# Value products spread through the first maxima, a weight load one slot ahead, and another order and split of the last chunk

## The chip, the cores and the metric

The kernel runs on one core of a Trainium2 chip. The metric is the device time of one execution in microseconds (us); the kernel before was timed three times. Its engines are PE (TensorE, matrix products and transposes), DVE (VectorE), ACT (ScalarE), POOL (GpSimd) and SP (SyncE, which here only issues DMAs). Each works through a program of its own, in order, and waits on semaphores.

## The reference

One transformer layer on x of 4096 tokens x 256 channels, in float32:

```
n  = layernorm(x)
q  = n @ q_w.T + q_b                                  4096 tokens
xd = depthwise conv(n, 3 taps, stride 2) + conv_b     2048 tokens
k, v = xd @ k_w.T + k_b, xd @ v_w.T + v_b
a  = softmax(q k^T / 4) v       16 heads of width 16, 4096 x 2048 scores each
x  = x + a @ out_w.T + out_b
m  = layernorm(x)
h  = bitlinear(m, w_fc) + gate * (m @ v.T @ fast_b.T @ u.T)     hidden 1024
x  = x + bitlinear(relu(h)^2, w_proj)
```

`bitlinear` takes a scale from the mean absolute value of each row of the weight, and sets each weight to -1, 0 or 1 times that scale.

## The kernel before

**Attention.** Queries stand in 8 chunks of 512 tokens. Each chunk has four head groups of four heads, so there are 32 blocks (b). A block runs over 16 key tiles (kt) of 128 keys: 512 steps. In a step PE computes four score tiles (`score_tile`, L466), ACT takes their exponential (L1038) into a ring of eight buffers, and PE multiplies the tiles of the step before with the values (`times_v`, L485), two pieces of 256 columns in most steps and all 512 at once in the first and last step of a block.

**Maxima.** The exponential needs each query's maximum beforehand. PE computes those scores once more with queries on the output partitions (`max_scores`, L445). Two products of 512 keys fill one of two double banks (`wide`), which is a unit; DVE reduces it (`reduce_max`, L770). Unit n may be written only when DVE has reduced unit n-2. A block has 32 units, two in each step, and they run about a block and a quarter ahead. DVE then combines the four partial maxima (`combine_max`, L778), POOL splits them into two parts (`split_max`, L1233 and L1236), PE turns them (`place_max`, L456), ACT copies them to `mrows` and SP sends them as two additional rows of the queries. The first `score_tile` of the block waits for that.

**Prologue.** Four slices of 1024 tokens are normalised, transposed, convolved and turned into keys and values. The value products (`values_of`, L411) are two calls per slice; each has four float32 products, which the trace shows as eight matmuls. ACT copies the bank, POOL adds the bias (`add_value_bias`, L1225). The 32 units of block 0 and six of block 1 belong to the prologue too: PE's list has a call of `max_scores` for two units (`early + 4` counts half units) after most steps of the preparation.

**Weights.** The ternary weights are made in blocks 0 to 3, in 24 slots at kt 0, 3, 5, 8, 11 and 14 of each block. Slots 2 to 9 are the eight row tiles of w_fc. Slots 10 to 16 and 17 to 23 are the two row tiles of w_proj. In the first slot of the seven SP issues the load (L1459), DVE waits for it and computes the scale (`scales`, L795 to L801) and POOL makes the first half of the row ternary (L1240 to L1248, with `scaled` false); POOL makes the second half in the fourth. In the fourth and the seventh slot PE transposes (L521). Within a step each engine does its attention work first, then the slot.

**Chunks.** When a chunk's four groups are done, its output projection, second norm and feed-forward network are put into slots of the next four blocks. The last chunk has no attention beside it and runs as a tail: turn `attn`, `project` (PE L543, DVE add L841, statistics L716 and L720) for both halves of 256 tokens, `norm` on POOL (four small operations, L1178 to L1184), `normalise_late` on DVE (L871), `turn_x2` on PE (L529), the rounded part on ACT (L1085) and the rest on DVE (L878), then the hidden tiles f = 0 to 7. A hidden tile is six matmuls (`widen`, L565), Relu on ACT (L1099), a square, its rounded copy and the rest after rounding, and four matmuls (`narrow`, L574). PE does narrow(f-3) behind widen(f). Before the change DVE does all three elementwise operations of tiles 0, 2, 3, 5 and 7 (L888, L890, L892) and POOL those of tiles 1, 4 and 6 (L1311, L1313, L1315). The end is ACT's scaling (L1105), a transpose back (L586), an add (L855) and the store.

The order of the work is written out by hand in each engine's function; the tables `segments` and `USE` give the slots and the banks.

## Time and profile before

| | us |
|---|---|
| median of 3 runs (lowest, highest) | 1713.96 (1713.62, 1719.68) |
| profiled execution | 1714.91 |
| its span, first to last instruction | 1713.1 |

| engine | busy us | share of the span |
|---|---|---|
| PE | 1647.3 | 96% |
| DVE | 1360.0 | 79% |
| ACT | 1265.8 | 74% |
| POOL | 393.3 | 23% |

Busy time is the union of an engine's instructions. The mean granted clock of PE was 0.986 of full speed: 2.4 GHz, except in stretches at 1.2 GHz. A timeline row gives the start in us from the start of the span, the duration from the first to the last of the merged instructions, the engine, the line, the operation with output and input, their number, and in brackets the engine's idle time before it with what ended it.

### The profile page before, as it was taken

What the parts mean: (1) busy time and instruction counts of PE and PEld (TensorE: products, weight loads), DVE (VectorE), ACT (ScalarE), POOL (GpSimd) and SP (SyncE); (2) the same over time, 40 slices, a digit from 0 to 9 for tenths busy, and PEclk for the clock granted to TensorE, in tenths of its full rate; (3) what the DMA queues carried; (4) which work ended last, traced back from release to release, by engine and by line L of the source; (5) the groups of instructions that cost most, each with busy time, mean ns of one, the idle gap of its engine ahead of it and who ended that gap; (6) DMA issues with size and microseconds to landing.
All of it is one profiled execution on the core that took longest, in us unless ns stands there. A gap on an engine that the chain in (4) does not pass through costs nothing. (4 is left out here: it accounts for less than half of the span.)

```text
span 1713.1 us, 35991 instructions
## 1 busy us (share of the span) xinstructions
PE 1647.3 (96%) x13330; PEld 696.8 (41%) x13330; DVE 1360.0 (79%) x1387; ACT 1265.8 (74%) x2333; POOL 393.3 (23%) x503
## 2 busy tenths in 40 slices
PE   5999999999999999999999999999999999999986
PEld 3534333344434444344434444344434444344435
DVE  7778787988789877997789887997789877997504
ACT  6457676877777777877777776877777876877781
POOL 7344313023201330023201330023201230023203
PEclk9989899999999999999999999999999999999998
DMA  6521121201001010201001010201001010200000
GB/s 185 104 56 51 50 68 38 45 2 20 2 14 32 2 20 8 39 2 20 2 14 32 2 20 2 45 2 20 2 14 32 2 20 2 45 2 2 2 25 13
DMA packets 32587, 45.29 MB, mean 26 GB/s; under 512 B 4340, under 2 KB 19076, under 8 KB 32404
## 3 DMA queue, kind: packets, MB, share of 16 engines
q1 hardware_dynamic: 32416, 43.00, 11.0%
q8 instruction: 109, 1.79, 0.5%
q14 instruction: 62, 0.51, 0.1%
HBM read 27.68 MB, written 14.68 MB: 25 GB/s over the span
## 5 line engine op out<-in xcount | busy, mean ns | idle before, releaser
L770 DVE TENSOR_REDUCE maxes<-wide 128x2 f32<-128x1024 f32 x1024 | 1236.0, 1224 | 228.3 <-PE wide L445 227.3
L1038 ACT ACTIVATE ring<-bank 128x512 f32<-128x512 f32 x2011 | 1087.8, 596 | 270.2 <-PE bank L466 187.0
L445 PE MATMUL wide<-keys,queries 48*128 48x512 f32 x2048 | 748.0, 452 | 13.4 <-DVE maxes L770 12.9
L466 PE MATMUL bank<-queries,keys 50*128 50x512 f32 x2011 | 748.5, 450 | 12.0 <-ACT ring L1038 9.3
L485 PE MATMUL bank<-ring,values 128*17 128x256 f32 (+1 forms) x7680 | 630.9, 401 | 3.5 <-ACT ring L1038 2.7
L466 PEld LDWEIGHTS bank<-queries,keys 50*128 50x128 f32 x2011 | 309.4, 186 | 473.8 <-ACT ring L1038 319.8
L445 PEld LDWEIGHTS wide<-keys,queries 48*128 48x128 f32 x2048 | 302.8, 186 | 34.0 <-issue 33.3
L485 PEld LDWEIGHTS bank<-ring,values 128*17 128x17 f32 x7680 | 127.3, 95 | 326.4 <-issue 237.1
L1233 POOL TENSOR_SCALAR mparts<-maxs 128x16 fp32r<-128x16 f32 x32 | 7.1, 221 | 499.7 <-DVE maxs L778 480.3
L1311 POOL TENSOR_TENSOR relu<-relu 128x512 f32<-128x512 f32 x56 | 58.3, 1042 | 251.2 <-ACT relu L1093 250.9
L1315 POOL TENSOR_TENSOR hidden<-relu,hidden 128x512 fp32r<-128x512 f32 x56 | 72.1, 1287 | 4.7
L574 PE MATMUL bank<-hidden,w 128*128 128x512 f32 x240 | 64.7, 408 | 0.0
L1093 ACT ACTIVATE relu<-bank 128x512 f32<-128x512 f32 x56 | 33.5, 598 | 41.3 <-PE bank L565 41.3
L1279 POOL TENSOR_TENSOR x<-x,ob_all 128x1024 f32<-128x1024 f32 x8 | 19.0, 2376 | 159.6 <-DMA x<-x 159.6
L574 PEld LDWEIGHTS bank<-hidden,w 128*128 128x128 f32 x240 | 42.9, 188 | 17.0 <-ACT ring L1038 5.0
L565 PE MATMUL bank<-xT_hi,w_hi 128*128 128x512 f32 x116 | 41.9, 442 | 0.0
L1178 POOL TENSOR_SCALAR rstd<-meanvar 128x2 f32<-128x2 f32 (+1 forms) x20 | 4.9, 244 | 153.1 <-DVE meanvar L720 149.5
L1302 POOL TENSOR_SCALAR xT_hi<-attnT 128x512 fp32r<-128x512 f32 x14 | 8.7, 620 | 132.2 <-ACT attnT L1065 132.2
L565 PE MATMUL bank<-xT_hi,w_lo 128*128 128x512 f32 x116 | 36.4, 395 | 0.0
L565 PE MATMUL bank<-xT_lo,w_hi 128*128 128x512 f32 x116 | 36.3, 393 | 0.0
L1313 POOL TENSOR_SCALAR hidden<-relu 128x512 fp32r<-128x512 f32 x56 | 34.8, 621 | 4.9
L423 PE MATMUL bank<-xnT,qw 128*128 128x512 f32 x64 | 33.4, 647 | 0.0
(146 smaller groups left out, 891.7 us busy)
## 6 DMA issues: line engine op xcount, KB each, us to landing
queries<-q_parts SPq DMA_DIRECT2D x96, 128.0 KB, 4.1
q_parts<-xT_lo SPq DMA_DIRECT2D x30, 256.0 KB, 2.0
x<-x SPq DMA_DIRECT2D x8, 512.0 KB, 5.8
out<-x SPq DMA_DIRECT2D x16, 256.0 KB, 2.2
keys<-k_parts SPq DMA_DIRECT2D x24, 128.0 KB, 4.4
ring<-x SPq DMA_DIRECT2D x2, 1024.0 KB, 6.5
x_slice<-x SPq DMA_DIRECT2D x2, 1024.0 KB, 11.2
queries<-mrows SPq DMA_DIRECT2D x128, 4.0 KB
```

The costliest lines, as they stand in the source:

```text
L423: ins = e.matmul(bank, qw[:, k, hc * P:(hc + 1) * P], xnT[:, k, 1 + c * CH:1 + (c + 1) * CH], start=(k == 0), stop=(k == KC - 1))
L445: ins = e.matmul(bank[:, half * BANK:(half + 1) * BANK], queries[rows, b % SLOTS, gp, q * P:(q + 1) * P], keys[rows, b % NG * GP + gp, at ...
L466: e.matmul(bank, keys[rows, b % NG * GP + g // 2, kt * P:(kt + 1) * P], queries[rows, b % SLOTS, g // 2, :]).then_inc(s_score, 1)
L485: ins = e.matmul(pv_bank[32 * g:32 * g + VW, cols], values[:, kt, b % NG * G + g, :], probs[(G * step + g) % RING][:, cols], start=(kt == ...
L565: ins = e.matmul(bank, w[:, k, at], xT[:, k, :], start=(n == 0 and k == 0), stop=(n == 2 and k == KC - 1))
L574: ins = e.matmul(banks[i], w2[:, f, k * P:(k + 1) * P], hidden[:, j, f, :], start=(f == 0 and j == 0), stop=(f == FT - 1 and j == HALVES - 1))
L770: e.tensor_reduce(maxes[:, b % 2, q, 2 * gp:2 * gp + 2, at], wide[n % 2][:, :].rearrange("p (j n) -> p j n", j=2), AX_X, ALU.max) \
L1038: e.activation(probs[n % RING], banks[USE["s", n][0]], ACT.Exp).then_inc(s_exp, 1)
L1093: e.activation(relu[:, :], bank, ACT.Relu).then_inc(s_emptied[i], 1)
L1311: e.tensor_tensor(buf, buf, buf, ALU.mult).then_inc(s_hidden, 1)
L1313: e.tensor_scalar(hidden[:, 0, f, :], buf, 1.0, 1.0, ALU.mult, ALU.mult).then_inc(s_hidden, 1)
L1315: e.tensor_tensor(hidden[:, 1, f, :], buf, hidden[:, 0, f, :].bitcast(F32), ALU.subtract) \
```

## The change

- PE's prologue: the two value products of slice 2 are followed by two units each, as those of slices 0 and 1 were; so are those of slice 3, behind `place_max(0)`. Before, the last four units of block 0 stood together, then both value products of slice 2, two units, `place_max(0)`, both value products of slice 3, four units. POOL adds slice 2's bias ahead of `split_max(0)`.
- w_proj: SP's load stays in the first slot of seven, DVE's scale moves to the second, POOL's two ternary halves to the second and third. PE's transposes stay in the fourth and seventh.
- Last chunk: DVE projects both halves before it normalises the first. The wait of `project` for the rows of the same chunk's first half goes.
- Hidden tiles of the last chunk: DVE squares all eight, ACT makes the rounded copy, DVE the rest. POOL does none.

```diff
-            for s in range(2):
+            for s in range(3):
                 for pair in range(2):
                     values_of(s, pair)
                     early = max_scores(early, early + 4)
-            early = max_scores(early, 2 * BLOCK_UNITS)
-            for pair in range(2):
-                values_of(2, pair)
             early = max_scores(early, early + 4)
             place_max(0)
             for pair in range(2):
                 values_of(3, pair)
+                early = max_scores(early, early + 4)
             early = max_scores(early, 2 * before_loop)
...
-                    if late_lane(f - LATE_LAG):
-                        e.wait_ge(s_hidden_dve, late_done(f - LATE_LAG))
-                    else:
-                        e.wait_ge(s_hidden, 3 * FT * LAST + late_done(f - LATE_LAG))
+                    e.wait_ge(s_lower_late, f - LATE_LAG + 1)
...
-                elif (i - 2 - FT) % 7 == 0:
+                elif (i - 2 - FT) % 7 == 1:
                     c = (i - 2 - FT) // 7
                     e.wait_ge(s_wrow[c], 16 * 4)
...
-                    e.wait_ge(s_rows2, QT * c + HT * h)
+                    e.wait_ge(s_rows2, QT * c)
...
             def square_late(f):
                 i, k = USE["h", LAST, f]
-                n = late_done(f) - 3
                 e.wait_ge(s_emptied[i], k + 1)
-                if n == 0:
-                    j, k = USE["n", LAST - 1, KC - 1]
-                    e.wait_ge(s_filled[j], k + 1)
-                e.tensor_tensor(probs[f], probs[f], probs[f], ALU.mult).then_inc(s_hidden_dve, 1)
-                e.wait_ge(s_hidden_dve, n + 1)
-                e.tensor_copy(hidden[:, 0, f, :], probs[f]).then_inc(s_hidden_dve, 1)
-                e.wait_ge(s_hidden_dve, n + 2)
+                e.tensor_tensor(probs[f], probs[f], probs[f], ALU.mult).then_inc(s_square_late, 1)
+
+            def lower_late(f):
+                e.wait_ge(s_upper_late, f + 1)
                 e.tensor_tensor(hidden[:, 1, f, :], probs[f], hidden[:, 0, f, :].bitcast(F32), ALU.subtract) \
-                    .then_inc(s_hidden_dve, 1)
+                    .then_inc(s_lower_late, 1)
...
             for h in range(2):
                 project(LAST, h)
+            for h in range(2):
                 normalise_late(h)
             for h in range(2):
                 lower_x2_late(h)
-            for f in range(FT):
-                if late_lane(f):
+            for f in range(FT + 1):
+                if f < FT:
                     square_late(f)
+                if f > 0:
+                    lower_late(f - 1)
...
+            def round_late(f):
+                if f == 0:
+                    i, k = USE["n", LAST - 1, KC - 1]
+                    e.wait_ge(s_filled[i], k + 1)
+                e.wait_ge(s_square_late, f + 1)
+                e.copy(hidden[:, 0, f, :], probs[f]).then_inc(s_upper_late, 1)
...
-            for f in range(FT):
-                widen_late(f)
+            for f in range(FT + 1):
+                if f < FT:
+                    widen_late(f)
+                if f > 0:
+                    round_late(f - 1)
...
-                    if at in (0, 3):
-                        ternary_of_proj(c, at // 3)
+                    if at in (1, 2):
+                        ternary_of_proj(c, at - 1)
...
             add_value_bias(1)
+            add_value_bias(2)
             split_max(0)
-            add_value_bias(2)
             add_value_bias(3)
...
-            i, k = USE["n", LAST - 1, KC - 1]
-            e.wait_ge(s_filled[i], k + 1)
-            for n, f in enumerate(LATE_POOL):
-                square(FT * LAST + n, ("h", LAST, f), probs[f], f)
```

## Rows read from the trace of the kernel before

**Rows 1.** The page, part 1: busy us (share of the span) xinstructions.
```profile
PE 1647.3 (96%) x13330; PEld 696.8 (41%) x13330; DVE 1360.0 (79%) x1387; ACT 1265.8 (74%) x2333; POOL 393.3 (23%) x503
```
**Rows 2.** Stretches: length; busy (x) of PE, PEld, DVE, ACT, POOL; clock; DMA; GB/s.
```profile
94.20:106.50 12.30, 11.71 (x34) 4.04 (x34) 8.66 (x9) 5.11 (x9) 0.00 (x0) 0.58 0.01 2
...
202.10:215.90 13.80, 11.16 (x68) 3.96 (x67) 8.76 (x10) 6.21 (x12) 10.62 (x9) 0.63 0.02 6
...
266.60:279.60 13.00, 8.91 (x42) 3.17 (x44) 8.57 (x10) 5.92 (x11) 8.67 (x7) 0.74 0.10 37
...
400.00:800.00 400.00, 395.98 (x3366) 163.73 (x3360) 335.65 (x315) 311.52 (x577) 77.80 (x104) 1.00 0.08 15
```
**Rows 3.** Waits, whole span: total us, times, longest us.
```profile
PE wide L445 <- DVE maxes L770: 12.9, 13, 3.9
```
**Rows 4.** Timeline of the prologue's end and of the loop's first steps.
```profile
72.38 1.99 PE L411 MATMUL bank<-kv_w,prep 128*128 128x256 f32 x8
...
74.85 6.88 DVE L770 TENSOR_REDUCE maxes<-wide 128x2 f32<-128x1024 f32 x6 [0.24 <-PE wide L445]
...
80.34 6.13 PE L411 MATMUL bank<-kv_w,x_slice 128*128 128x256 f32 x16
81.77 0.22 DVE L778 TENSOR_REDUCE maxs<-maxes 128x16 f32<-128x64 f32 x1
...
87.07 0.66 PE L456 MATMUL bank<-ident,mparts 128*128 128x128 f32 x4
...
94.49 0.40 PE L466 MATMUL bank<-queries,keys 50*128 50x512 f32 x1
...
101.69 3.78 PE L423 MATMUL bank<-xnT,qw 128*128 128x512 f32 x4
```
**Rows 5.** Timeline around both loads of w_proj, and an undisturbed end of a block.
```profile
202.18 0.63 PE L485 MATMUL bank<-ring,values 128*17 128x256 f32 x8
...
202.94 1.22 DVE L795 TENSOR_REDUCE wstats<-prep 128x1 f32<-128x1024 f32 x1 [1.54 <-DMA prep<-w_proj]
...
205.87 0.80 PE L445 MATMUL wide<-keys,queries 48*128 48x512 f32 x2 [2.64 <-DVE maxes L770]
...
215.89 0.63 PE L485 MATMUL bank<-ring,values 128*17 128x256 f32 x8
...
217.10 0.62 PE L485 MATMUL bank<-ring,values 128*17 128x256 f32 x8
...
223.93 1.05 PE L485 MATMUL bank<-ring,values 128*17 128x512 f32 x8
...
266.64 0.63 PE L485 MATMUL bank<-ring,values 128*17 128x256 f32 x8
...
268.64 1.22 DVE L795 TENSOR_REDUCE wstats<-prep 128x1 f32<-128x1024 f32 x1 [3.09 <-DMA prep<-w_proj]
...
279.55 1.05 PE L485 MATMUL bank<-ring,values 128*17 128x512 f32 x8
```
**Rows 6.** Timeline of the tail.
```profile
1675.60 0.25 DVE L720 BATCH_NORM_AGGREGATE meanvar<-stats 128x2 f32<-128x6 f32 x2
...
1677.58 0.73 DVE L871 TENSOR_SCALAR x<-x,rstd,shift 128x256 f32<-128x256 f32 x2 [1.74 <-POOL shift L1184]
...
1682.67 1.09 PE L529 MATMUL bank<-ident,x 128*128 128x128 f32 x4 [3.58 <-DVE x L871]
...
1685.25 1.19 PE L565 MATMUL wide<-xT_hi,w_hi 128*128 128x512 f32 x2 [1.49 <-DVE xT_lo L878]
...
1702.29 0.60 ACT L1099 ACTIVATE ring<-wide 128x512 f32<-128x512 f32 x1 [1.72 <-PE wide L565]
...
1703.64 1.39 DVE L890 CAST hidden<-ring 128x512 fp32r<-128x512 f32 x1
...
1704.80 0.73 PE L574 MATMUL wide<-hidden,w 128*128 128x512 f32 x2 [0.68 <-POOL hidden L1315]
...
1706.58 0.69 ACT L1105 ACTIVATE x<-wide,wstats 128x512 f32<-128x512 f32 x1 [3.69 <-PE wide L574]
```

More of the change, by code:

```diff
@@ L234, in build_layer @@
         s_xT_late = sem("s_xT_late")
-        s_hidden_dve = sem("s_hidden_dve")
+        s_square_late = sem("s_square_late")
+        s_upper_late = sem("s_upper_late")
+        s_lower_late = sem("s_lower_late")
         RING_BANKS = (0, 1, 3)
@@ L693, in tensor @@
                 turn_back(LAST, h)
-        LATE_POOL = (1, 4, 6)
-        def late_lane(f):
-            return f not in LATE_POOL
-        def late_done(f):
-            return 3 * sum(1 for i in range(f + 1) if late_lane(i) == late_lane(f))
         def vector(e):
```

## The prediction

> **What bounds the kernel now.** I read the page's busy shares first: PE is busy for 96% of the span [rows 1], so a microsecond counts if it is PE's, or if PE waits in it. Then the stretches: in the long middle PE is busy 396 of 400 us at the full granted clock [rows 2]. There is nothing to win there, and a delay or a gain ahead of it reaches the end as it is. The same view shows three early stretches with a granted clock of 0.58, 0.63 and 0.74: part of each ran at 1.2 GHz, the lower of the two levels, where PE's work takes twice its time. The list of waits says where PE stood still for DVE's maxima: 13 times, 12.9 us in all, one of them 3.9 us [rows 3]. The timelines [rows 4 to 6] put these into three places, and the change touches all three: the end of the prologue, the two loads of w_proj, and the tail.
>
> **The loads of w_proj.** SP issues the load and DVE, in the same slot, waits for it: 1.54 us the first time, 3.09 us the second [rows 5]. DVE also reduces the maxima, of which PE can be only two units ahead, so PE stops: for 2.64 us before its first unit, and again behind the second load. Each time the clock then fell, and the steps behind ran at half speed; that is the larger part. I take the loss from times_v, which stands twice in a step. First load: from the group at 202.18 to that at 215.89 are 13.71 us. Undisturbed it would be five intervals of 1.21 us (215.89 to 217.10) and one place_max, which is four transposes of 0.66 us together [rows 4], of which 0.6 us show: 6.7 us. The loss is 7.0 us. Second load: from 266.64 to 279.55 are 12.91 us; the same piece of the block before, 217.10 to 223.93, took 6.83 us [rows 5]. The loss is 6.1 us. Together 13.1 us.
>
> The change leaves the load and moves DVE's scale one slot on, two or three steps of 2.4 us later. DVE waited 3.09 us for the slower load, and the new slot is at least 4.8 us later, so it has landed. What stays is the scale itself: the reduction of 1.22 us and three small operations, 1.7 us of DVE in all. An undisturbed DVE has two reductions of 1.15 us (six in 6.88 us, [rows 4]) in each step of 2.42 us, but PE has two banks: it asks for the bank of a unit 1.21 x 2 = 2.42 us after it began it, and the reduction ends some 1.7 us after that beginning, so about 0.7 us of delay are free. I book 0.9 us for the first w_proj tile, and nothing for the second: there the scale comes at kt 0, and a query product of some 2 us on PE at kt 1 gives DVE time to catch up. Bounds: 0 to 3.4 us for both (all of the scale on PE's path). A stop of 0.9 us should not bring the clock down; the two that did were 2.6 and 3.9 us long. POOL's halves now follow each other: in the two stretches POOL does 9 operations in 10.6 us and 7 in 8.7 us [rows 2], so the five of a half take some 7 us, and the first half is ready some 9 us behind the slot's start and the second some 16 us. PE's transposes come five steps (12 us and two query products) and then more than ten steps behind; split_max, queued behind them on POOL, comes a block's eleven steps on. I cost this at nothing; without that cover it would be at most 2 us a tile. SP's queue is unchanged. Net: 13.1 - 0.9 = 12.2 us, between 9.7 and 13.1.
>
> **The prologue.** Until 74 us PE alternates a value product of 1.99 us with two units of 0.7 us, which keeps both PE and DVE nearly full. Then four units of block 0 go at DVE's pace (1.15 us each, with PE half idle), the clock falls, and the two value products of slice 2 take 6.13 us in place of 2 x 1.99 = 3.98 us, with DVE out of work. PE turns the maxima only at 87.07, though DVE had them at 81.77 + 0.22 us [rows 4]. After the change the value products fill the gaps. Going on from the reduction at 74.85 (unit 26): product to 77.0, units 28 and 29 to 77.7 (29 waits for the reduction of 27), product to 79.7, units 30 and 31, which DVE has reduced at 82.3. The combination is then at 82.4, 0.6 us later than now, and place_max, behind POOL's two small operations, at 83.4 in place of 87.07. POOL's bias of slice 2, now ahead of the split, has its input at 80.3 and is done by 81.6, hidden. Then a product (to 85.7), two units, a product, two units: the last begins near 88.9, and the first score tile near 89.3; it was at 94.3 (the load ahead of the row at 94.49). That is 5.0 us. The DMAs behind place_max set a limit: in the kernel before the score tile came 7.4 us behind place_max without waiting for them, so they allow it by 90.8 at the latest, which would leave 3.5 us.
>
> The stretch behind, 94.2 to 106.5, had a clock of 0.58 [rows 2]; its query product took 3.78 us in place of 2. At the full clock it has two steps, of which the first is DVE's pace (three units, 3.5 us), 0.5 us for a small product, 2.4 us, 2.0 us and a times_v of 1.0 us: 9.4 to 10 us in place of 12.3. I take 2.4 us. The clock should hold, as the only thin stretch left is 80 to 83.4 us, with two units in it. Together 5.0 + 2.4 = 7.4 us; bounds 1.5 us (clock low, below) and 8.5 us.
>
> **The clock, rule against row.** The Trainium skill, TensorE: Matmul & The Clock Gate (Part 1, What's actually happening), says that the check behind the clock runs freely and doesn't start with the kernel, so that the place of a change of level differs from run to run. By that rule one execution with the clock high at 83 us would not show that the next has it too, and the prologue's gain would be 7.4 us in some runs and some 1.5 us in others. By the rows alone it is 7.4 us. The trace has a single execution and can't show the spread.
>
> **The tail.** Now: the first half's statistics end at 1675.85, POOL's four operations hold DVE for 1.74 us, DVE normalises for 0.73 us and only then adds the second half. The second half's transposes start at 1682.67 and widen(0) at 1685.25 [rows 6]. After: DVE adds and measures the second half (now that, with POOL's 1.74 us and the 0.73 us of normalising, fills 1678.3 to 1682.55, so alone it takes 1.8 us: 1675.9 to 1677.7) while POOL does the first half's norm; it normalises the first half until 1678.5 while POOL does the second half's norm (to 1679.4), and the second half until 1680.2. The transposes start at 1680.3: 2.4 us earlier, and all behind them as much. Here the clock is low already, and may stay so; if it rose sooner, up to 1 us more. The first half's transposes are 0.2 us later, hidden. In the loop the loosened wait is worth nothing: the second half's project comes two steps, 4.8 us, behind the first, longer than POOL's chain.
>
> The squares: widen(7) ends at 1702.25 (its Relu starts at 1702.29), and narrow(6) waits for POOL until 1704.80; narrow(7) then follows in 1.0 us, and ACT's scaling starts at 1706.58 [rows 6]. After: Relu(7) to 1702.9, round(6) on ACT to 1703.5 (0.6 us, like the Relu) beside square(7) on DVE to 1703.6 (0.7 us: today's copy starts at 1703.64; the rest has the same two inputs and gets 0.7 us too), rest(6) to 1704.35, round(7) to 1704.25, rest(7) to 1705.05. narrow(6) starts at 1704.4, narrow(7) right behind it at 1705.3, and the scaling at 1706.1: 0.5 us earlier. The order on ACT has a price: round(f) stands behind Relu(f+1), which waits for PE, so rest(f) comes 2.1 us behind the end of widen(f+1). PE wants it behind widen(f+3), at least 2.8 us later, so PE waits only for f = 6. ACT has 1.2 us a tile and DVE 1.4, against PE's 2.3. Bounds: 0.5 us lost (if ACT's copy took 1 us) and 1 us won. Together 2.4 + 0.5 = 2.9 us.
>
> The Trainium skill, VectorE: DVE Perf Modes (Mode 2x_2P), says that a copy of one float32 tensor within SBUF runs at two elements a cycle on VectorE; by it the rounded copy is better left there and ACT's 0.6 us is a loss. The trace's copy beside POOL took 1.39 us [rows 6], so as long as POOL works the rule's speed isn't there. By the rule the squares would be 0.2 us slower than booked, by the row they are as booked.
>
> **Sum.** 12.2 + 7.4 + 2.9 = 22.5 us off the span of 1713.1 us. The profiled execution took 1714.91 us (1.8 us around its span; 0.95 us above the median of 1713.96). 1714.91 - 22.5 = 1692.4 us; that is 21.6 us below the median, 1.3%.
>
> **Rivals.**
> - The clock falls in the prologue all the same. For: from 80 to 83.4 us PE has only two units, and the stops of 2.64 and 3.9 us were enough. Against: PE is full before and after. Both value products of slice 3 then cost 2 us more each, and the first steps stay slow: 7.4 shrinks to 1.5 us. Time 1698.3 us.
> - The scale stops PE in its new place. DVE gets 1.7 us more at kt 14, with 0.7 us to spare; if PE stops for long enough that the clock falls there, half of the 7.0 us of the first load comes back, and with 1.7 us for the second tile some 5 us in all. Against: the stops seen were longer, and DVE didn't have to wait for the load in them. Time 1697 to 1698 us; with the first rival as well, 1703.
> - Slower than before: the loop locks into a worse rhythm. DVE, ACT and PE hand over to each other within a step of 2.42 us, and all enter the loop at another offset. If every block from 4 to 31 took 0.8 us more, the 22.5 us were gone (28 x 0.8); at 1 us it is 1692.4 + 28 = 1720 us. Against: 396 of 400 us busy [rows 2] leave no room for an offset to matter, and each block begins with the same waits.
> - The change does not do what it says: the load isn't landed one slot later. It has 4.8 us more against a wait of 3.09. If the loads took longer, up to 3.1 us of each wait came back and the low clock with it: at most the 13.1 us again, 1705 us.
>
> **How the numbers follow.** Forecast 0.64; clock in the prologue 0.19; scale in its new place 0.11, with or without the first; load not landed 0.01; the loop's rhythm 0.05, of which 0.02 slower and 0.03 near no change. The forecast's own range is 1689 to 1696 us. The range for 8 in 10 reaches to the first two rivals: 1688 to 1700 us. A measurement of this kernel can tell 0.5%, 8.6 us, from no change: faster by more than that are all cases but the last ones, 0.95; within it 0.03; slower 0.02.
>
> **What would show it.** Right: DVE's L795 without a wait on the load and PE's L445 without a wait over 1 us near 200 and 265 us; a granted clock of 1.00 from 80 us to the tail; the first score tile near 89 us; place_max(0) near 83; in the tail 2.4 us less from the last times_v to widen(0), and no POOL in its second half. Wrong: a stretch with a clock near 0.5 behind 83 us or behind the new slot, or a middle in which PE is busy less than 99%.

## The result, and the profile after

The changed kernel took 1698.43 us (median of 5 runs, 1697.24 to 1704.42). The kernel before, run beside it on the same chip, took 1713.96 us (median of 5, 1713.39 to 1724.24). The ratio is 0.989, with a 95% interval of 0.9866 to 0.9914: faster by 1.1%, 15 to 23 us. The forecast was 1692.4 us with a range of 1688 to 1700. Direction and range held. The likeliest value was 6 us too low; the time is that of the first rival, the clock that falls in the prologue all the same (1698.3).

The profiled execution took 1697.24 us, 1695.1 of them its span, with a mean granted clock of 0.993; before it was 1714.91, 1713.1 and 0.986. The page, part 1, of the changed kernel (against [rows 1]):

```profile
PE 1639.6 (97%) x13330; PEld 694.3 (41%) x13330; DVE 1356.4 (80%) x1388; ACT 1269.6 (75%) x2341; POOL 383.0 (23%) x494
```

PE executes the same 13330 matmuls in 7.7 us less busy time: I take that part for time at the low clock that is gone (24.7 us at 1.2 GHz are left of 49.5). The other 10.3 us of the 18.0 us in the span are idle time of PE that is gone. ACT has 8 instructions more and POOL 9 fewer (the squares). The list of waits, whole span, in the form of [rows 3]:

```profile
PE wide L447 <- DVE maxes L757: 6.1, 11, 1.0
```

6.1 us in 11 waits, the longest 1.0, in place of 12.9 in 13 with one of 3.9. Two of the remaining ones stand behind the first w_proj tile's scale. Timeline of the changed kernel (start us, us, instructions, idle before and its releaser), against [rows 5]:

```profile
206.01 1.21 DVE L782 TENSOR_REDUCE wstats<-prep 128x1 f32<-128x1024 f32 x1
...
208.94 0.50 PE L447 MATMUL wide<-keys,queries 48*128 48x512 f32 x2 [0.72 <-DVE maxes L757]
...
210.07 0.50 PE L447 MATMUL wide<-keys,queries 48*128 48x512 f32 x2 [0.39 <-DVE maxes L757]
...
261.67 1.21 DVE L782 TENSOR_REDUCE wstats<-prep 128x1 f32<-128x1024 f32 x1
...
262.95 1.99 PE L425 MATMUL bank<-xnT,qw 128*128 128x512 f32 x4
```

Neither reduction has a wait on the load any more (1.54 and 3.09 us before). The first one makes PE stop for 0.72 and 0.39 us; behind the second comes a query product at full speed (1.99 us), and PE doesn't stop. Now the stretches, with the columns of [rows 2], of the changed kernel:

```profile
82.00:89.00 7.00, 6.32 (x18) 4.08 (x18) 3.19 (x5) 1.18 (x2) 0.78 (x3) 0.51 0.01 2
89.00:95.80 6.80, 5.06 (x25) 2.90 (x24) 6.39 (x6) 2.87 (x5) 2.04 (x2) 1.00 0.20 58
95.80:102.70 6.90, 6.79 (x18) 2.33 (x20) 4.29 (x5) 2.18 (x4) 0.00 (x0) 0.51 0.01 2
206.00:211.00 5.00, 3.88 (x34) 1.45 (x36) 4.93 (x9) 3.87 (x8) 3.14 (x2) 1.00 0.00 1
262.00:268.00 6.00, 5.91 (x34) 2.04 (x34) 5.61 (x9) 4.05 (x8) 4.41 (x3) 1.00 0.16 56
400.00:800.00 400.00, 395.68 (x3343) 164.06 (x3342) 335.46 (x315) 311.00 (x576) 76.05 (x101) 1.00 0.09 17
```

The clock is 1.00 around both scales, where it had been 0.63 and 0.74. The middle is as full as it was. But the prologue still has two stretches at 0.51, that is at 1.2 GHz: 82 to 89 us and again 95.8 to 102.7. The timeline of the prologue says what ran in them (against [rows 4]):

```profile
77.62 2.00 PE L413 MATMUL bank<-kv_w,x_slice 128*128 128x256 f32 x8
...
80.09 2.36 DVE L757 TENSOR_REDUCE maxes<-wide 128x2 f32<-128x1024 f32 x2 [0.24 <-PE wide L447]
...
81.46 0.50 PE L447 MATMUL wide<-keys,queries 48*128 48x512 f32 x2 [0.97 <-DVE maxes L757]
82.48 0.22 DVE L765 TENSOR_REDUCE maxs<-maxes 128x16 f32<-128x64 f32 x1
82.59 0.79 PE L447 MATMUL wide<-keys,queries 48*128 48x512 f32 x2 [0.63 <-DVE maxes L757]
83.48 1.08 PE L458 MATMUL bank<-ident,mparts 128*128 128x128 f32 x4
84.35 3.62 PE L413 MATMUL bank<-kv_w,x_slice 128*128 128x256 f32 x8
...
91.58 0.39 PE L468 MATMUL bank<-queries,keys 50*128 50x512 f32 x1
...
98.91 3.78 PE L425 MATMUL bank<-xnT,qw 128*128 128x512 f32 x4
```

The order is the forecast one, and place_max comes at 83.48 (forecast 83.4, before 87.07). But two waits of PE on the maxima, 0.97 and 0.63 us, lie side by side at 80.5 to 82.6, the clock falls at 82.1, and a value product behind that takes 3.62 us instead of 2.00. The first score tile is at 91.58 (its load at 91.36) and not near 89.3, and the query product of the first steps takes 3.78 us, as before.

Where did the time come from? I read the start of the same exponential on ACT in both traces; the difference is what has been gained by that point of the program. (Exponential 0 is the first; a block has 64.)

```
exponential    before     after     gained so far
0                94.93      92.01       2.92
8               107.06     104.14       2.92
64                                      2.92
128             218.19     208.25       9.94    first load of w_proj: 7.0
192             267.72     259.12       8.60    scale in its new place: -1.3
256             321.31     306.62      14.69    second load: 6.1
1984           1628.71    1614.00      14.71    27 blocks: 0.0
last           1666.65    1651.94      14.71
end of span    1713.1     1695.1       17.95    tail: 3.2
```

The tail of the changed kernel (timeline, against [rows 6]):

```profile
1660.89 0.25 DVE L707 BATCH_NORM_AGGREGATE meanvar<-stats 128x2 f32<-128x6 f32 x2
1661.10 0.69 DVE L828 TENSOR_TENSOR x<-bank,x 128x512 f32<-128x512 f32 x1
...
1664.80 0.74 DVE L858 TENSOR_SCALAR x<-x,rstd,shift 128x256 f32<-128x256 f32 x2 [1.20 <-POOL shift L1180]
...
1665.68 0.87 PE L531 MATMUL bank<-ident,x 128*128 128x128 f32 x4 [1.30 <-DVE x L858]
...
1668.05 1.19 PE L567 MATMUL wide<-xT_hi,w_hi 128*128 128x512 f32 x2 [1.49 <-DVE xT_lo L865]
...
1685.25 0.60 ACT L1085 ACTIVATE ring<-wide 128x512 f32<-128x512 f32 x1 [1.21 <-PE wide L567]
...
1685.88 0.69 DVE L871 TENSOR_TENSOR ring<-ring 128x512 f32<-128x512 f32 x1 [1.02 <-ACT ring L1085]
...
1686.61 0.62 ACT L1092 CAST hidden<-ring 128x512 fp32r<-128x512 f32 x1 [0.25 <-DVE ring L871]
1687.23 0.73 PE L576 MATMUL wide<-hidden,w 128*128 128x512 f32 x2
...
1688.94 0.69 ACT L1098 ACTIVATE x<-wide,wstats 128x512 f32<-128x512 f32 x1 [1.71 <-PE wide L576]
```

DVE goes from the first half's statistics straight to the second half's sums (1660.89, 1661.10). From the last exponential to widen(0) are 16.11 us in place of 18.60, from there to Relu(7) 17.20 in place of 17.04, from Relu(7) to ACT's scaling 3.69 in place of 4.29 (1702.29 to 1706.58 in [rows 6]), and from the scaling to the end 6.2 in place of 6.5.

### The profile page after: what moved, and what is told of

Its sections match the earlier page's. It is cut to its first block, busy times and chain, and to the rows that moved or that the text cites. A ratio compares the mean times of both kernels' runs of the same rounds, so it can differ in the third digit from the quotient of the medians.

```text
span 1695.1 us, 35991 instructions
## 1 busy us (share of the span) xinstructions
PE 1639.6 (97%) x13330; PEld 694.3 (41%) x13330; DVE 1356.4 (80%) x1388; ACT 1269.6 (75%) x2341; POOL 383.0 (23%) x494
## 4 chain that ended last, share of the span: by engine, by line
PE 91%; ACT 3%; DVE 3%; issue 2%; POOL 0%; DMA 0%; ACTq 0%; DVEq 0%; POOLq 0%
PE bank L487 32%; PE bank L468 27%; PE wide L447 11%; PE bank L567 5%; PE bank L576 4%; ACT ring L1024 2%; PE bank L425 2%; PE bank L545 2%; DVE maxes L757 1%; PE bank L458 1%; PE bank L531 1%; PE bank L413 1%; PE bank L496 1%; PE wide L567 1%; PE bank L588 0%
## 6 DMA issues: line engine op xcount, KB each, us to landing
x_slice<-x SPq DMA_DIRECT2D x2, 1024.0 KB, 10.2
```

## Experiments

Each kernel ran next to the kernel before on the same chip; ratios are to that. On the chips of these three series the kernel before had medians of 1720.75, 1719.63 and 1720.48 us, so only ratios and traces are compared with the result above.

```
                        median us (lowest - highest)   runs  ratio [95%]               mean clocks
e1 prologue alone       1720.01 (1709.49 - 1724.74)    12    0.9995 [0.9974, 1.0016]   .981 - .991
e2 loads alone          1711.64 (1706.84 - 1712.64)     8    0.9943 [0.9923, 0.9963]   .986, .990
e3 filled               1702.62 (1699.36 - 1704.98)     6    0.9900 [0.9877, 0.9924]   .988 - .992
e4 filled + query       1704.83 (1704.35 - 1706.61)     6    0.9917 [0.9896, 0.9938]   .988, .989
e5 the change again     1699.07 (1697.08 - 1700.67)     4    0.9880 [0.9863, 0.9896]   .992 - .994
e6 scale at kt 0        1697.43 (1693.36 - 1702.21)     4    0.9870 [0.9850, 0.9891]   .988 - .994
e7 query between        1699.27 (1699.02 - 1704.30)     4    0.9887 [0.9871, 0.9902]   .990 - .994
e8 squares undone       1697.98 (1697.49 - 1700.27)     4    0.9875 [0.9860, 0.9890]   .992, .993
e9 ternary earlier      1697.90 (1697.75 - 1699.61)     4    0.9872 [0.9857, 0.9887]   .992, .993
e10 all of them         1695.46 (1693.97 - 1696.24)     4    0.9853 [0.9836, 0.9869]   .994 - .996
e11 load moved instead  1713.62 (1711.03 - 1716.94)     5    0.9958 [0.9943, 0.9973]   .985 - .988
```

### e1 and e2: each early part alone

e1 is the kernel before with the change's prologue only, e2 with its w_proj segments only (DVE's scale and POOL's halves one slot later).

```diff
 # e1
-            for s in range(2):
+            for s in range(3):
                 for pair in range(2):
                     values_of(s, pair)
                     early = max_scores(early, early + 4)
-            early = max_scores(early, 2 * BLOCK_UNITS)
-            for pair in range(2):
-                values_of(2, pair)
 ...
                 values_of(3, pair)
+                early = max_scores(early, early + 4)
 ...
-            split_max(0)
             add_value_bias(2)
+            split_max(0)
 # e2
-                elif (i - 2 - FT) % 7 == 0:
+                elif (i - 2 - FT) % 7 == 1:
 ...
-                    if at in (0, 3):
-                        ternary_of_proj(c, at // 3)
+                    if at in (1, 2):
+                        ternary_of_proj(c, at - 1)
```

> The kernel before with the prologue's part of the change alone (three slices of value products interleaved, slice 3 too, POOL's bias ahead of the split). Theory (the clock fell in the thin stretch behind the last units of block 0, which took most of the gain): the first exponential comes some 2.9 us earlier and all later ones as much; a stretch at 1.2 GHz begins between 81 and 84 us; median 1713.96 - 2.9 = 1711 us. Rival (the clock's fall is chance of one profiled execution, most executions keep it high): 7.4 us, median near 1706.5 us. Both w_proj stops stay as they were.

> The kernel before with the w_proj part alone (scale one slot on, ternary halves in slots 2 and 3). Theory: both stops of PE and the 1.2 GHz stretches near 205 and 270 us go; 7.0 + 6.1 us come back and 1.3 us are paid for the scale at kt 14: 11.8 us, median near 1702 us. Rival (half of the loss is not the load but the scale's own 1.7 us of DVE, which stops PE in any place): 13.1 - 3.4 = 9.7 us, median 1704 us.

**e1** measured as no change: 0.9995. Its interval has room for the theory's 2.9 us, not for the rival's 7.4. Its twelve runs lie between 1709.49 and 1724.74 us, and they follow the mean granted clock: 0.991 in the fastest, 0.981 in the slowest. At 1.2 GHz a stretch takes twice its time, so a mean clock of 0.991 says about 31 us at the low level (0.009 x 2 x 1708) and 0.981 about 65 us; half of the difference of 34 us, 17, is the work's loss, and the times differ by 15.3. The kernel didn't change between these runs. Stretches of e1's profiled execution (columns as above):

```profile
81.00:94.00 13.00, 10.32 (x49) 6.41 (x48) 11.17 (x11) 2.94 (x5) 4.97 (x6) 1.00 0.08 25
94.70:104.90 10.20, 10.10 (x27) 3.03 (x25) 6.64 (x7) 3.95 (x7) 0.00 (x0) 0.50 0.01 2
118.60:132.30 13.70, 13.70 (x64) 4.50 (x63) 6.46 (x6) 5.19 (x10) 8.59 (x11) 0.50 0.04 11
```

Here the clock held at 1.00 exactly where it fell in the changed kernel's profile, from the same instructions. The two waits ahead of `place_max(0)` were there too (0.96 and 0.63 us at 84.57 and 85.70). The first exponential came at 92.68 us, though the value products began 2.9 us later than before (the clock had fallen at 26 us in this execution, and 1.3 us had been lost ahead of that); the piece from them to the first exponential had shrunk by 5.2 us, as forecast (5.0). Then the clock fell at 94.7 and once more at 118.6 us, with PE busy for all of those 13.7 us, and between exponentials 8 and 40 5.4 us were lost again. So the prologue's new order is worth its 5 us where the clock holds, and by the mean clocks it doesn't hold everywhere in most executions.

**e2** came out at 0.9943, 9.8 us (6.4 to 13.2), where 12.2 had been booked; its runs fall into two groups, 1706.8 to 1707.8 us at a clock of 0.990 and 1711.6 to 1712.6 at 0.986. Its profiled execution is one of the second. Timeline and stretches of e2 behind the first scale:

```profile
215.49 0.50 PE L445 MATMUL wide<-keys,queries 48*128 48x512 f32 x2 [0.72 <-DVE maxes L770]
...
216.62 0.80 PE L445 MATMUL wide<-keys,queries 48*128 48x512 f32 x2 [0.39 <-DVE maxes L770]
```
```profile
205.00:216.00 11.00, 10.28 (x101) 3.95 (x93) 10.36 (x13) 9.26 (x18) 2.04 (x4) 1.00 0.10 38
216.60:226.80 10.20, 10.18 (x31) 3.09 (x31) 5.06 (x5) 4.67 (x9) 9.61 (x8) 0.50 0.00 0
```

The two waits are those of the changed kernel to the hundredth, 0.72 and 0.39 us. There the clock stayed at 1.00; here it was 0.50 for 10.2 us, and between exponentials 128 and 192 the kernel lost 5.6 us against before: 1.3 are the price of the scale, as in the changed kernel, and 4.3 that of the fall. That is the second rival (some 5 us), seen at work, in a part of the executions.

### e3 and e4: filling the two places where PE waits

e3 is the change with slice 3's first value product ahead of the last two maxima of the block, and two units between place_max and the second product. e4 also puts the query product of pair 1 into the first step (kt 0).

```diff
 # e3
+            values_of(3, 0)
             early = max_scores(early, early + 4)
             place_max(0)
-            for pair in range(2):
-                values_of(3, pair)
-                early = max_scores(early, early + 4)
+            early = max_scores(early, early + 4)
+            values_of(3, 1)
 # e4, as well
+        query_at[0, 0] = query_at.pop((0, 1))
```

> The changed kernel with slice 3's first value product moved ahead of the two units and place_max(0), and two units between place_max(0) and the second product, so that PE has 2 us of work where it had a thin stretch from 80 to 83.4 us. Theory (the thin stretch brings the clock down): no 1.2 GHz stretch near 82 us, first exponential at 88.5 to 90 us in place of 92.0, and 2 to 5 us less in all: median 1694 to 1696 us. The stretch at 95 us may stay, as the first step of the loop is still DVE's pace. Rival (the clock isn't the reason; the DMAs behind place_max or DVE's pace hold the first score tile): first exponential at 91 us or later, within 1 us of the changed kernel.

> As e3_fill, and the query product of block 0's kt 1 moved to kt 0, where PE otherwise waits for DVE's three units. Theory: PE's work in the first step is then dense enough that the second 1.2 GHz stretch (near 95 us) goes as well, and the query product takes 2.0 us in place of 3.8: a further 2.5 to 4 us, median 1691 to 1693 us. Rival (the query product at kt 0 only moves the wait, clock low all the same): same as e3_fill within 1 us.

Neither brought what it was made for. e3 gave 0.990 and e4 0.9917, against 0.989 and 0.988 for the change in its two measurements; e4 is rather slower, but its interval overlaps with the others. The fall in the prologue only moved: the profiled e3 was at the low clock from 85.9 (3.4 us long), 92.7 (10.2), 116.6 (13.7) and 215.6 (3.4); e4 from 87.0 (3.4), 93.9 (10.2), 117.7 (13.7) and 162.1 (3.4). A filled place of one microsecond was not enough; and behind it comes the fall at 117 us, which e1 had shown too.

### e5: the change again

The changed kernel once more, unedited, with a profile of its own.

> The changed kernel, unaltered, as the reference for the runs beside it and for how often the clock falls where. Theory (a 1.2 GHz stretch in the prologue, near 116 us and near 210 us comes or stays away by chance from execution to execution): 1697 to 1705 us, mean granted clock between 0.988 and 0.993, and the times follow the clock: about 1.5 us for each 0.001. Rival (the profiled execution is typical): all within 1 us of 1698.

0.988 [0.9863, 0.9896], as the first time. Ahead of the tail, the profiled execution was at the low clock from 83.6 (3.4 us), from 93.8 (6.8) and from 209.9 us (3.4), the last one not there in the first profile: it cost 1.06 us on top of the scale's 1.34. So the same kernel has the fall behind the first scale in one execution and not in another.

### e6: the scale where the query product covers it

The change, with the first tile's scale two slots behind its load (at kt 0, where the second tile has its own), and the transposes of that tile moved to match.

```diff
-                elif (i - 2 - FT) % 7 == 1:
+                elif (i - 2 - FT) % 7 == SCALE_AT[(i - 2 - FT) // 7]:
 ...
+        SCALE_AT = (2, 1)
+        TURN_AT = ((4, 6), (3, 6))
```

> The changed kernel with the first w_proj tile's scale one slot later still (kt 0 of the next block, ahead of a query product; its ternary halves at kt 0 and 3, its transposes at kt 5 and 11). Theory (what stays of the load's cost is DVE's 1.7 us at kt 14, which holds PE 0.72 and 0.39 us and sometimes brings the clock down): 1.3 us less in every execution and no 1.2 GHz stretch near 210 us; median 1.3 to 3 us under the changed kernel. Rival (the 1.7 us hold PE in any step): as the changed kernel within 0.5 us, with the waits of 0.7 us at kt 1.

0.987 [0.985, 0.9891], within the noise of e5. The trace says what the times can't: from exponential 128 to 192 this kernel took 1.3 us less than the change, which is the price seen above, and between 200 and 290 us the list of waits has no row of PE on DVE. The saving was covered in the profiled execution by a fall at 117 us. A wait stands ahead of it; from the waits between 105 and 125 us of e6:

```profile
PE bank L513 <- ACT ring L1026: 0.9, 1, 0.9
```

PE turns the first ternary weights and waits 0.9 us there, in a step with little else in it. The kernel before, both profiles of the change, e7 and e8 have the same wait (0.92 us at 115.72 us in the changed kernel) and no fall behind it.

### e7: the query product between the second and third score tile

e4 with the query product two tiles into the first step.

```diff
                     score_tile(b, kt, g)
+                    if step == 0 and g == 1:
+                        queries_of(1)
                     at = max_scores(...)
```

> The changed kernel with slice 3's first product ahead of place_max(0) (as e3_fill), and the query product of pair 1 between the second and third score tile of the loop's first step, where PE waits for DVE's units. Theory (the low clock from 95 us on comes from PE's thin work under DVE's pace): the stretch gets dense, the clock stays up from 94 us, the query product takes 2.0 us: first exponential as in e3_fill, that of step 2 (the ninth) 5 us or more ahead of the changed kernel's. Rival (DVE's pace alone sets the first step, and the clock falls before it in any case): the ninth exponential within 1.5 us of e3_fill's place.

0.9887, no gain. The product stood where it should, but ACT's and DVE's parts of it stayed behind the step's exponentials and maxima, and PE waited for them. Timeline of e7:

```profile
99.84 0.60 PE L507 MATMUL bank<-vlr,fbT 16*16 16x256 f32 x2 [2.33 <-DVE xT_lo L753]
```

A wait of 2.33 us was made in place of the one filled, and the clock fell behind it (101.2 us). The ninth exponential came at 104.94 us, 1.0 behind that of e3, which is what the rival said. But this execution had also lost 2.7 us against before by 74 us, part of it at a fall of the clock at 26 us, as in e1; up to 101 us its clock held.

### e8: the squares as before

The change with only the last chunk's squares put back: DVE and POOL share the tiles, ACT copies none.

```diff
-            for f in range(FT + 1):
-                if f < FT:
+            for f in range(FT):
+                if late_lane(f):
                     square_late(f)
-                if f > 0:
-                    lower_late(f - 1)
```

> The changed kernel with the squares of the last chunk as before (DVE five tiles, POOL three). Theory: from the last Relu to ACT's scaling 4.3 us again in place of 3.7, so 0.6 us slower at most, which the times can't tell; DVE's copy beside POOL takes 1.2 to 1.4 us again. Rival (the squares carry more of the tail, through DVE's earlier tiles): widen(7) itself is later by 1 us or more.

0.9875 [0.986, 0.989] against 0.988: half a microsecond can't be told in the times. The timeline can. The tail of e8:

```profile
1685.12 0.60 ACT L1098 ACTIVATE ring<-wide 128x512 f32<-128x512 f32 x1 [1.72 <-PE wide L565]
...
1685.78 1.81 POOL L1314 TENSOR_TENSOR hidden<-ring,hidden 128x512 fp32r<-128x512 f32 x1
...
1686.48 1.38 DVE L888 CAST hidden<-ring 128x512 fp32r<-128x512 f32 x1
...
1687.64 0.73 PE L574 MATMUL wide<-hidden,w 128*128 128x512 f32 x2 [0.68 <-POOL hidden L1314]
...
1689.41 0.69 ACT L1104 ACTIVATE x<-wide,wstats 128x512 f32<-128x512 f32 x1 [3.69 <-PE wide L574]
```

Relu(7) to scaling is 4.29 us again, with the old wait on POOL, against 3.69: the squares are worth 0.60 us, nothing more. From the last exponential to Relu(7) both take 33.3 us, so the rival isn't seen. This execution also had no fall at 82 us. Its first exponential came at 89.71 us (forecast for it: 89.3 + some 0.6) and the ninth at 101.13, 5.9 us earlier than before, of the 7.4 booked. In return its clock fell at 208.1 us, for 6.8 us, behind the same two waits at the first scale (0.72 and 0.40 us), and 2.8 us were lost there beside the scale's own 1.3.

### e9 and e10: the wait at 117 us taken away, and all of it together

e9 is e6 with POOL's first ternary tile made a kt earlier, so that PE needn't wait for it. e10 is e9 with e3's order, and e7's query product with its ACT and DVE parts moved right behind it.

```diff
 # e9
-        WEIGHT_KT = (0, 3, 5, 8, 11, 14)
+        WEIGHT_KT = (0, 2, 5, 8, 11, 14)
 # e10, on ACT and DVE
                     e.activation(probs[n % RING], ..., ACT.Exp).then_inc(s_exp, 1)
+                    if n == 1:
+                        round_queries(1)
 ...
+                if step == 0:
+                    reduce_max(goal[0], goal[0] + 1)
+                    lower_queries(1)
+                    reduce_max(goal[0] + 1, goal[1])
```

> As e6_scale_kt0, and the second weight slot of each block at kt 2 in place of kt 3, so that POOL starts the first ternary tiles one step earlier. Theory (the long 1.2 GHz stretch that some executions show from 117 to 131 us comes from PE waiting 0.9 us for POOL's first ternary tile in thin steps, and costs 5.4 us when it comes): that wait and that stretch are gone in every execution; median 1694 to 1696 us with little spread. Rival (the stretch comes from the thin steps themselves, not from the wait): still there in some executions, median as e6_scale_kt0 (1697) within 1 us.

> As e9_early_ternary, and slice 3's first value product ahead of place_max(0), and pair 1's query product inside the loop's first step, now with ACT's and DVE's parts of it right behind it (in e7_query_between PE waited 2.3 us for DVE's part). Theory: ninth exponential at 98 to 100 us in place of 103 to 104, no 1.2 GHz stretch from 93 us on, median 1689 to 1692 us. Rival (DVE's pace of 1.15 us a unit sets all of this stretch and the clock falls in any case): ninth exponential not before 102 us, median within 1.5 us of e9_early_ternary.

**e9**: 0.9872, as e6 in the median, but its four runs lie within 1.9 us and e6's within 8.9; its profile has neither the 0.9 us wait nor a long low stretch near 117 us. Its theory had been 1694 to 1696 us. With four runs each, and with the wait found without a fall in five profiles (above), that the wait brings the clock down there is not shown.

**e10**: 0.9853 [0.9836, 0.9869], 1695.46 us, with the highest clock of all, 0.994 to 0.996. Stretches of its profiled execution:

```profile
82.00:95.00 13.00, 10.34 (x44) 5.11 (x42) 10.71 (x11) 4.61 (x8) 2.76 (x4) 1.00 0.07 26
95.20:102.00 6.80, 6.52 (x29) 2.02 (x29) 4.75 (x5) 3.26 (x6) 0.00 (x0) 0.50 0.84 196
```

The clock holds from 82 to 95 us; the first exponential is at 89.05 (forecast 89.3 plus 0.6) and the ninth at 100.56, 6.5 us ahead of before. It beats the kernel before by 1.5%, and by the ratios the change by some 4 us; the two were not run in one series, and their intervals overlap a little (0.9863 against 0.9869). By exponential 256 its trace is 3.0 us ahead of the change's. One low stretch of the prologue, 95 to 102 us, is still there, as in each profile of this study, and the median forecast, 1689 to 1692 us, wasn't reached. There is a second one, at 153.2 us, and it has no wait ahead of it. Stretches of e10:

```profile
138.00:153.20 15.20, 15.20 (x126) 7.01 (x124) 13.78 (x19) 11.60 (x22) 10.05 (x13) 1.00 0.08 20
...
153.20:156.60 3.40, 3.40 (x16) 0.98 (x14) 1.14 (x6) 1.57 (x4) 2.36 (x3) 0.51 0.14 39
```

By the profile PE had been busy for 15.20 of 15.20 us, and the clock fell all the same. e1, e4 and e6 have such a stretch near 162 us. So a wait ahead of a fall is not by itself shown to be its cause, here or in the prologue.

### e11: the load moved ahead instead of the scale back

The kernel before with SP's loads of w_proj one slot earlier and DVE's scale where it was.

```diff
-                elif i >= 2 + FT and (i - 2 - FT) % 7 == 0:
-                    c = (i - 2 - FT) // 7
+                if i >= 1 + FT and (i - 1 - FT) % 7 == 0 and (i - 1 - FT) // 7 < KC:
+                    c = (i - 1 - FT) // 7
```

> The kernel before with only the loads of w_proj issued one slot earlier (kt 8 and kt 11), scale and ternary in their old places. Theory (the stops came from the load that DVE waited for, and what stays is the scale's 1.7 us at a place without spare time): DVE no longer waits for the load; PE still waits 0.7 to 1.1 us behind the first scale, as in e2_loads_only; the same time as e2_loads_only against its kernel before, ratio 0.993 to 0.995. Rival (the place matters more: at kt 11 the scale follows the combination of the maxima at once): PE waits 1.3 us or more there, the clock falls more often, and less than half of the 13 us comes back.

0.9958 [0.9943, 0.9973], about 7 us of the loads' 12, just outside the 0.993 to 0.995 forecast; the interval overlaps with that of e2, so the times don't tell the two places apart. DVE waits for no load any more, but the scale stands where nothing covers it. Waits of PE between 195 and 290 us in e11, and then in e2:

```profile
PE wide L445 <- DVE maxes L770: 2.1, 3, 1.0
```
```profile
PE wide L445 <- DVE maxes L770: 1.1, 2, 0.7
```

Three waits of together 2.1 us against two of 1.1: the second scale now stops PE too, for 1.0 us. With the scale left where it was, more than half of the 13.1 us is back, so the wait for the DMA was the larger part of the loss, the scale's place the smaller.

## Why the prediction was right or wrong

- **What bounds the kernel.** Right. What was gained by exponential 256 (14.69 us) was still there at exponential 1984 (14.71). The rival of the loop's rhythm had nothing: 27 blocks moved it by 0.02 us. (In the profiles of e1 to e4 and e9 to e11, taken on another chip than those of e5 to e8, the same blocks took 0.6 to 1.4 us more, evenly and at the full clock; no profile of the kernel before was kept there, so behind exponential 256 such small differences between traces say nothing of an edit.)
- **The loads of w_proj.** Right, in size too: 7.0 and 6.1 us for the two losses, both met to a tenth, less 1.3 for the scale (booked 0.9): 11.8 against 12.2 us. One sentence of it was too sure: "A stop of 0.9 us should not bring the clock down". The stop was 0.72 + 0.39 us. Seven profiles have it, to 0.02 us: the clock held behind it in three (the change, e4, e7) and fell in four, for 4.3 us in e2, 1.2 in e3, 1.1 in e5 and 2.8 in e8. So the second rival came more often than its chance of 0.11 said, though mostly for less than its 5 us.
- **The prologue.** This step failed. Its order and its instants at the full clock were right: place_max at 83.48 against 83.4, and where the clock held (e8) the first exponential at 89.71, within 0.2 us of what was forecast. The sentence that failed is "The clock should hold, as the only thin stretch left is 80 to 83.4 us". In the changed kernel's profile it fell at 82, directly at the end of that stretch, and cost 1.6 us in the first value product and 0.4 in `place_max`; the first score tile came 2.1 us late (its load at 91.36 against 89.3), 2.9 us earlier than before instead of 5.0. The next term, 2.4 us for the stretch behind, was not there at all: exponentials 0 and 8 gained the same 2.92 us. A place that PE passes with 0.97 and 0.63 us of waiting had been called thin and harmless, against falls that stood behind waits of 2.64 and 3.9 us. The whole step gave 2.9 us for 7.4, and alone (e1) 0.9 us with an interval of 2.8 slower to 4.5 faster. The trace of the kernel before already had a fall behind waits just as short, in the very stretch that the prediction describes ("PE half idle, the clock falls"), and the same pair of waits went without a fall in e1 and e8. Before, timeline and then the stretch that follows, at 0.50:

```profile
76.22 0.49 PE L445 MATMUL wide<-keys,queries 48*128 48x512 f32 x2 [0.96 <-DVE maxes L770]
...
77.35 0.50 PE L445 MATMUL wide<-keys,queries 48*128 48x512 f32 x2 [0.64 <-DVE maxes L770]
```
```profile
78.40:85.20 6.80, 6.38 (x16) 4.51 (x17) 3.55 (x4) 0.59 (x1) 0.83 (x3) 0.50 0.00 0
```

- **The rule and the row.** The Trainium skill, TensorE: Matmul & The Clock Gate (Part 1, What's actually happening), was weighed for exactly this: the check runs freely, so the place of a change of level differs from run to run. The runs agree: unchanged kernels ranged over 15.3 us (e1, clock 0.981 to 0.991) and 7.2 us (the change, 0.988 to 0.993), and of six profiles with the change's prologue four had the fall at 82 to 84 us (both of the change, e6, e9), and those of e1 and e8 had not. The prediction named that effect and then booked the value of a run with a steady clock as the forecast; the weighing should have moved the likeliest time, or at least the chance of the first rival, 0.19. The time lies outside the forecast's own range (1689 to 1696 us) and inside the wider one only because that reached to the first two rivals.
- **The tail.** Right: 3.2 us for 2.9. The order of the sums gave 2.5 (2.4 booked). The clock has little part in that: it came back only behind widen(0), 4.3 us behind before and 4.7 us behind now (low from 1679.3 us for 10.2, and from 1665.9 us for 6.8). The squares gave 0.6 (0.5 booked), confirmed by e8. The rest, 0.1 us, is outside both (17.20 for 17.04, and 6.2 for 6.5 at the end). But the ground given for ACT's copy was weak. The row of 1.39 us was a copy beside POOL, and in the changed kernel POOL is out of the squares: there the row to compare ACT's 0.62 us with is DVE's copy with POOL idle, 0.43 us (last section; the kernel before had one too, at 1700.09 us), so some 0.2 us may lie in it. A version with all three steps on DVE was not run. The Trainium skill, VectorE: DVE Perf Modes (Mode 2x_2P), has such a copy run at two elements a cycle; the 0.43 us, beside 0.69 us for the square of the same size, goes that way, the rows beside POOL don't. The order of the sums was not undone by itself; its share is read from the two traces only.
- **The sum.** Loads 0.4 us short, prologue 4.5 short, tail 0.3 over: 22.5 booked, 17.95 found in the span. The remaining 1.5 us of the median's miss are between the profiled execution and the median (1.2), and around the span (0.3). That the median meets the first rival's 1698.3 us to 0.1 us is therefore partly luck: that rival had booked a loss of 5.9 us in the prologue, where 4.5 were found.

Added up, the parts measured alone give less than the whole: 9.8 (e2), 0.9 (e1) and some 3 us for the tail are 14, and the change gave 19 to 21 us in the ratios. In e1 and e2 the profiles have a further low stretch that the change's profile lacks (from 118.6 us in e1, from 121.0 and 216.6 in e2). That moved work meets the clock's low stretches elsewhere is therefore the likely reason; it isn't shown, and why the whole meets fewer of them than its parts is open. What makes the clock fall at one place in one execution and not in the next is open too. Open is also why a low stretch that begins between 92 and 101 us came in every profile, e10's included, and whether the change and e10 differ when run side by side.

## What to carry to other kernels

Where a granted clock below 1 accounts for part of a loss, price the two things apart: the wait is gone in each execution, the low clock only in some, so give the forecast as a mixture and read several runs' mean clocks before you believe one trace. When an engine's slot is moved away from a late DMA, look at what lies beside the new slot: a scale beside a query product of PE cost nothing, beside plain steps 1.3 us and, in four profiles of seven, a stretch at the low clock. Compare two traces by the start of the same numbered instruction; it shows each gain at its place, also where the medians can't tell 1 us.

## What the runs showed of the hardware

- Two waits of 0.72 and 0.39 us within one step of 2.4 us stood ahead of a fall to 1.2 GHz in e2, e3, e5 and e8, and of none in e4, e7 and the changed kernel's first profile. The waits were the same to 0.02 us in all seven, so they don't decide it alone. In e10 the clock fell at 153.2 us with PE busy for the 15.20 us ahead.
- A low stretch isn't ended by full work at once: in e1 PE was busy 13.70 of 13.70 us from 118.6 us on, at 0.50 throughout.
- VectorE's rounding copy of 128x512 within SBUF took 0.43 us in two of e8's five and 1.20 to 1.41 us in the other three. Timeline of e8's tail, DVE and then POOL:

```profile
1672.30 0.43 DVE L888 CAST hidden<-ring 128x512 fp32r<-128x512 f32 x1
...
1676.19 1.41 DVE L888 CAST hidden<-ring 128x512 fp32r<-128x512 f32 x1
...
1678.97 1.20 DVE L888 CAST hidden<-ring 128x512 fp32r<-128x512 f32 x1
...
1675.71 1.61 POOL L1314 TENSOR_TENSOR hidden<-ring,hidden 128x512 fp32r<-128x512 f32 x1
...
1678.84 1.04 POOL L1310 TENSOR_TENSOR ring<-ring 128x512 f32<-128x512 f32 x1 [1.52 <-ACT ring L1098]
```

With POOL idle it took 0.43 us. The two long ones shown began while POOL was in an operation and ended 0.28 and 0.29 us after that one did (1677.60 against 1677.32, 1680.17 against 1679.88); so did the third, in the rows of e8 above (1687.86 against 1687.59). They look blocked for as long as POOL's operation runs. The Trainium skill, SBUF — State Buffer (SBUF: two separate sides), calls the port pair that the two engines share an exclusive lock, held for the whole instruction; these rows agree with it.
